# Causal attention and feed-forward block: VectorE's copy of the weighted sums moved behind the step's main operation

**Profile.** How to read it: one execution, slowest core, us unless ns; L and a number is a source line. 1 busy time by engine, 2 the same in 40 slices (tenths; PEclk the granted TensorE clock), 3 DMA queues, 4 the chain that set the end, 5 groups by cost and what they waited for, 6 DMA issues and landing times.

```text
span 424.7 us, 8760 instructions
## 1 busy us (share of the span) xinstructions
PE 368.2 (87%) x2907; PEld 190.1 (45%) x2907; DVE 328.3 (77%) x539; ACT 327.3 (77%) x364; POOL 230.1 (54%) x367
## 2 busy tenths in 40 slices
PE   3557688899999999999899989999999998999863
PEld 1132233345455444645464446444544454345453
DVE  4874668987978788778978897879878867696643
ACT  1102398998998988798889899898889998999621
POOL 4313535823687449633975388645873446344631
PEclk9955899999999999999999999999999999899958
DMA  3254587786622774166634763376318620100000
GB/s 97 87 152 119 157 261 195 215 230 175 197 91 59 192 198 160 48 176 183 173 88 120 188 185 106 90 187 185 114 50 208 165 79 1 51 26 1 2 26 25
DMA packets 37807, 53.74 MB, mean 127 GB/s; under 512 B 3522, under 2 KB 35266, under 8 KB 36190
## 3 DMA queue, kind: packets, MB, share of 16 engines
q1 hardware_dynamic: 34078, 51.49, 43.4%
q10 hardware_dynamic: 3696, 1.84, 1.7%
HBM read 38.69 MB, written 14.61 MB: 126 GB/s over the span
## 4 chain that ended last, share of the span: by engine, by line
PE 43%; DVE 19%; issue 11%; POOL 10%; SPq 7%; ACT 5%; DMA 3%; ACTq 1%; DVEq 0%; POOLq 0%
PE raw L511 17%; PE side_bank L511 13%; PE sums L511 10%; DVE probs L1004 9%; ACT probs L788 3%; POOL probs L892 2%; ACT probs L783 2%; SPq L401 2%; PE side_bank L598 2%; POOL x L927 2%; POOL x L923 2%; SPq L415 2%; POOL parts L905 2%; SPq L412 2%; DVE bn L1089 1%
## 5 line engine op out<-in xcount | busy, mean ns | idle before, releaser
L1004 DVE SCALAR_TENSOR_TENSOR probs<-probs,scal,raw 128x1024 f32<-128x1024 f32 x160 | 202.3, 1273 | 32.5 <-PE raw L511 32.0
L783 ACT ACTIVATE probs<-raw 128x1024 f32<-128x1024 f32 x160 | 163.9, 1025 | 38.4 <-PE raw L511 37.7
L892 POOL TENSOR_SCALAR_AFFINE_SELECT probs<-probs 128x256 f32<-128x256 f32 (+1 forms) x224 | 98.5, 457 | 137.3 <-ACT probs L788 136.8
L788 ACT ACTIVATE probs<-probs 128x1024 f32<-128x1024 f32 x160 | 169.3, 1060 | 0.9 <-DVE probs L1004 0.9
L511 PE MATMUL raw<-q_stack,k_stack 72*128 72x384 bf16 (+3 forms) x512 | 98.2, 304 | 17.3 <-DVE probs L1004 13.6
L511 PE MATMUL raw<-i_stack,j_stack 111*128 111x384 bf16 (+3 forms) x512 | 97.2, 302 | 2.4 <-ACT probs L783 2.3
L511 PE MATMUL sums<-probs,values 128*32 128x256 f32 (+2 forms) x1280 | 93.4, 392 | 4.2 <-POOL probs L892 4.0
L511 PEld LDWEIGHTS raw<-q_stack,k_stack 72*128 72x128 bf16 x512 | 38.1, 98 | 71.4 <-DVE probs L1004 46.9
L511 PEld LDWEIGHTS raw<-i_stack,j_stack 111*128 111x128 bf16 x512 | 42.2, 98 | 47.4 <-issue 16.9
L511 PEld LDWEIGHTS sums<-probs,values 128*32 128x32 f32 x1280 | 29.7, 109 | 50.0 <-issue 26.1
L899 POOL TENSOR_TENSOR whole<-whole,parts 128x512 f32<-128x512 f32 x22 | 26.1, 1188 | 23.5 <-DVE parts L1038 23.5
(11 more groups left out here) (144 smaller groups left out, 346.4 us busy)
## 6 DMA issues: line engine op xcount, KB each, us to landing
q_stack<-q_rows SPq DMA_DIRECT2D x21, 384.0 KB
k_stack<-k_rows SPq DMA_DIRECT2D x21, 384.0 KB
i_stack<-lattice_i SPq DMA_DIRECT2D x21, 288.0 KB
i_stack<-hamming_i SPq DMA_DIRECT2D x21, 288.0 KB
q_rows<-parts SPq DMA_DIRECT2D x8, 384.0 KB, 8.5
k_rows<-parts SPq DMA_DIRECT2D x8, 384.0 KB, 2.6
lattice_i<-parts SPq DMA_DIRECT2D x8, 288.0 KB
k_rows<-parts SPq DMA_DIRECT2D x8, 256.0 KB, 3.0
```

Source lines behind the costliest of these rows:

```text
L783: nc.scalar.activation(pair_probs(t), raw[:, t % PSUM_PAIRS, :].rearrange("p (u i) -> p u i", u=2), ACT.Tanh).then_inc(tanh_done, 1)
L788: nc.scalar.activation(pair_probs(t), pair_probs(t), ACT.Exp).then_inc(exp_done, 1)
L892: last = nc.gpsimd.affine_select(out=v, in_=v, compare_op=ALU.is_ge, fill=0.0, base=0, pattern=[[0, v.shape[1]], [1, P]], channel_multipli ...
L1004: v.scalar_tensor_tensor(out=o, in0=o, scalar=scal[:, 2:3], in1=raw[:, t % PSUM_PAIRS, :].rearrange("p (u i) -> p u i", u=2), op0=ALU.mult ...
```

**Old kernel.**

| | before |
|---|---|
| time, median of 3 runs | 427.74 us (426.52 to 428.01) |
| profiled execution: time, span | 426.69 us, 424.7 us |
| TensorE matmul busy | 368.2 us (87%) |
| VectorE busy | 328.3 us (77%) |
| ScalarE busy | 327.3 us (77%) |
| GpSimd busy | 230.1 us (54%) |
| main operation on VectorE (160) | 1273 ns each; 32.5 us of idle before them |
| copy of the sums on VectorE (15) | 692 ns each; 20.0 us of idle before them |
| TensorE's idle for VectorE's main | 13.6 us |

**Computes.**

```python
# x: (8, 512, 128), 16 heads of 8 dimensions
raw    = einsum('bhid,bhjd->bhij', q, k)
scores = alpha * tanh(raw / beta)
scores = scores + lam * hamming[:, None] + lat      # two bilinear terms of tanh features
scores = where(causal, scores, -inf)
attn   = softmax(scores)                            # (8, 16, 512, 512)
out    = einsum('bhij,bhjd->bhid', attn, v) @ out_w.T
x = layernorm(x + out)
x = layernorm(x + sigmoid(xr @ W_r.T) * (relu(xk @ W_k.T)**2 @ W_v.T))   # xr, xk mix x with the row before
```

**Change tried.** In VectorE's program for a period, the issue of `main` moves ahead of the two `if` branches that issue `sums_out`. Nothing else changes: in steps 5 and 15 the copy and its wait stand behind `main`, in the other steps the order is as it was.

```diff
                 for t in range(PAIRS):
+                    if t >= BIAS_LAG or post:
+                        main(*lagged(b, t, BIAS_LAG))
                     if t == VALUES_STEPS[-1] - PAIRS and post:
                         sums_out(b - 1, 1)
                     if t == VALUES_STEPS[PAIRS // 2 - 1]:
                         sums_out(b, 0)
-                    if t >= BIAS_LAG or post:
-                        main(*lagged(b, t, BIAS_LAG))
                     for stage, *a in PREP.get(t, []) if prep else []:
                         stage(b + 2, *a)
```

**Estimate beforehand.** The prediction took the chain of waits around step 5 to run through VectorE. Seven periods at 0.9 us give 6.3 us, less a little for the first and last: 421.9 us predicted, range 418.5 to 425.4 us.

**Outcome.** The kernel now needs 1.6% less time.

The changed kernel takes 420.64 us (median of 6 runs, 419.05 to 422.94), against 427.52 us for the kernel before, run beside it (median of 6, 426.52 to 429.52). The ratio is 0.9841, with a 95% interval of 0.98 to 0.9882: 6.9 us less by the medians, 5.0 to 8.6 us by the interval. The profiled execution took 420.74 us, its span is 418.8 us (before 424.7).

What follows compares the result with a forecast made beforehand.

Steps and rivals of the forecast that it cites:

- The path around step 5: Step 5, VectorE: main runs from about 141.6 to 142.9 inside 2.00 us of idle; the copy still starts at 143.28.
- The next main starts near 1.0 us earlier: Behind step 5's copy: next main near 144.4 instead of 145.41; the shift passes through ScalarE's larger gap of 1.53 us.
- Seven periods at 0.9 us each: Step 5's copy in periods 1 to 7: 7 x 0.9 = 6.3 us gained, less a little for first and last.
- Step 15 counts nothing: Step 15: main moves forward about 1.2 us, but TensorE is busy and VectorE later waits for it; no gain counted.
- The way to the other side: Step 5, late biases: transposes wait about 0.9 us in seven periods, near 434 us; chance of over 0.5% slower 0.04.

**Why the prediction was right, and where a size was off.**

The main cause: in step 5 of periods 1 to 5 VectorE stood idle for 2.00 us in front of the copy, because the copy waits for the last weighted sums, while a main operation of 1.27 us that was ready stood behind it in the program. With main ahead, the work is done in that idle time; the copy starts no later in periods 1 to 5, and all that follows it on VectorE comes about 1.0 us sooner. TensorE, which in period 2 had waited 0.48 us for the next main and then for the normalisation, works through, and ScalarE's gap behind it shrinks from 1.53 to 0.55 us. With step 5 alone changed the kernel took 421.44 us, 0.9858 of the kernel before (0.9816 to 0.99); the whole change took 420.64 us, 0.9841 (0.98 to 0.9882).

Point by point:

- *The path around step 5 runs through VectorE, and main fits into the idle stretch in front of the copy.* Right. The 2.00 us became 0.40 us of idle before the copy plus 0.32 us before main, read in period 2.
- *The next main starts near 1.0 us earlier, and the values' projection and ScalarE's gap move with it.* Right. Measured from the start of the copy, the next main came 1.10 us sooner (2.13 to 1.03) and the values' projection 0.96 us (4.18 to 3.22). With main early but three casts as filler behind the copy, which hold up what follows by 1.09 us, the projection came at 4.07 us and the kernel took 425.68 us, 0.9975 of the time before (0.9945 to 1.0006): what counts is when VectorE is through with the copy and what follows, not that the main of step 5 itself is done early.
- *Seven periods at 0.9 us each, 6.3 us, less a little for the first and last period.* The sum was near, its terms were not. From one period to the next the two traces drift apart by 0.95 to 1.01 us in periods 1 to 5, but only by 0.2 us in period 6 and 0.4 us to the end behind it. So 0.9 us was a little too small for five periods, and far too large for the last two, and that the sum came out near is in part luck. I had read one period and multiplied. Periods 6 and 7 prepare no further batch: TensorE has fewer projections there and reaches the weighted sums sooner. In the kernel before the copy's wait is 1.40 us in period 6 instead of 2.00, no cast follows the copy, and TensorE shows no wait for VectorE ahead of the values' projection (0.48 us in period 2), so there was little to win; in the kernel after the copy starts only when main is done, 0.45 us behind the end of the sums (318.96 and 318.51). The 0.4 us at the end need not be the change's alone: the granted clock fell in both traces there (0.76 from 365 to 370 us before, 0.81 from 360 to 365 after). In the run with step 15 alone changed, where it stayed at 1.00, the step-5 copies of periods 6 and 7 are 42.55 us apart, in the kernel before 44.01.
- *Step 15 counts nothing, since TensorE works without a gap and VectorE later waits for TensorE anyway.* Right in the time, and TensorE shows no wait there. With step 15 alone changed the kernel took 426.97 us, 0.9997 of the kernel before (0.9966 to 1.0027). But the freed time never reached VectorE's later wait, which is 0.59 us after and 0.60 us before: the cast behind the copy took 1.23 us instead of 0.62, beside an operation of GpSimd (the last section has the rows), and that used up VectorE's 0.67 us. Whether the later wait would have swallowed the shift is not shown.
- *The way to the other side: late biases put the copy behind a running main, and the transposes wait 0.9 us for it in each period.* This happens in step 5 of period 6, and it is small. There the transposes of the kernel after wait 0.21 us for the copy, as TensorE's timeline of that step shows:

```profile
317.11 0.61 PE L511 MATMUL raw<-i_stack,j_stack 111*128 111x256 bf16 x4
317.65 0.86 PE L511 MATMUL sums<-probs,values 128*32 128x128 f32 x16
...
319.79 0.63 PE L598 MATMUL side_bank<-ident,sums_sb 128*128 128x128 f32 x4 [0.21 <-DVE sums_sb L1067]
```

  The biases end at 317.72 and the last sums at 318.51, only 0.8 us apart; a main of 1.28 us does not fit between them. In period 2 of the kernel before they were 1.6 us apart (141.56 to 143.2). It also happens in step 15 of the first period (period 0), which the prediction had not asked for: the copy starts at 77.94 instead of 77.32 us, and the next weighted sums wait for it:

```profile
78.76 0.64 PE L511 MATMUL sums<-probs,values 128*32 128x256 f32 x8 [0.84 <-DVE sums_sb L1067]
```

  Nothing of it lasts: the kernel before has waits of 0.42 and 0.52 us for main in the same stretch, and behind them the kernel after is 0.26 us ahead (81.75 against 82.01), about as much as before this step (75.31 against 75.64).

What stays open: the traces differ by 5.9 us, of which 0.3 us arises before the change acts for the first time, and the medians by 6.9 us. The interval (5.0 to 8.6 us) holds these, and no run here separates them. Nor do the runs separate what the earlier main behind the copy and what the earlier normalisation brings: the filler held up both.

**What to carry to other kernels.**

On an engine that executes in order, look at what stands behind a wait: ready work behind an instruction that waits for another engine costs the length of the wait or of the work, whichever is shorter, if that engine's next results are awaited. The same reordering was worth nothing where no other engine waits for that engine in that stretch (step 15 here), and it loses most of its worth where the ready time of the moved work comes close to the end of the wait (period 6 here, 0.2 us instead of 1.0). So compare the two ready times in every kind of period, not in one.

**What the runs showed of the hardware.**

In step 15 of the kernel after, a cast from SBUF to SBUF that elsewhere takes 0.42 us took 1.23 us (164.20 to 165.43), with no wait in the trace to explain it: its input had been ready since 163.66. The cast and GpSimd's timeline in that stretch, after:

```profile
162.50 1.16 POOL L899 TENSOR_TENSOR whole<-feats,parts 128x512 f32<-128x512 f32 x1
...
163.99 1.16 POOL L899 TENSOR_TENSOR whole<-whole,parts 128x512 f32<-128x512 f32 x1
164.20 1.23 DVE L1043 CAST parts<-whole 128x512 bf16<-128x512 f32 x1
```

Before:

```profile
166.29 1.16 POOL L899 TENSOR_TENSOR whole<-whole,parts 128x512 f32<-128x512 f32 x1
...
167.11 0.62 DVE L1043 CAST parts<-whole 128x512 bf16<-128x512 f32 x1
```

GpSimd's second subtraction, which is on another part of the tile, began 0.21 us before the cast and ended at 165.15; the cast ended 0.28 us later. In the kernel before the cast stood later in the same subtraction (167.11 against 166.29 to 167.45), took 0.62 us, and ended the same 0.28 us behind it (167.73). It is so in step 15 of all five periods that have this cast (1.22 to 1.23 us after, 0.62 to 0.63 before). Across the kernel these casts went from 16.7 to 19.6 us. That the two engines exclude each other fits these times; no run took the subtraction away. The Trainium skill, page "SBUF — State Buffer", section "SBUF: two separate sides", says that VectorE in a two-port mode and GpSimd share a port pair under an exclusive lock, held for the whole instruction; these two pairs of times agree with it, though no trace shows whether this cast ran in such a mode. The kernel loses nothing by it here: the longer cast uses up the 0.67 us that VectorE had waited in front of the copy.

TensorE's granted clock differs from run to run of the same kernel: over the six runs of the kernel after its mean was 0.941 to 0.992, and the span was 421.0 us in the run with 0.941 and 417.0 us in one with 0.992, but not in step between them (418.6 us with 0.948, 418.8 us with 0.985). In the two traces compared above it was 0.50 (1.2 GHz) from 21.2 to 31.8 us in the kernel before and 1.00 (2.4 GHz) in the kernel after; in the 21.2 us ahead of that TensorE had been busy for 10.2 us in the kernel before and for 10.8 us in the kernel after. This stretch is in the set-up, long before the first copy of the sums, so the change does not act there; by the first copy of step 5 the two traces are 0.3 us apart (97.94 and 97.64).
